# Sturm counts by signs of leading minors, two halves in one operand, in place of pivots

**Profile.** One profiled execution on the slowest core, in us unless ns is written; L12 is line 12 of the kernel. 1 busy time (PEld: TensorE's weight loads), 2 busy tenths in 40 slices (PEclk: granted clock), 3 DMA queues, 4 the chain that ended last, 5 costly groups with the idle time before them and its releaser, 6 DMA issues.

```text
span 699.0 us, 13951 instructions; the slowest of 8 cores (696.5 to 699.0 us)
## 1 busy us (share of the span) xinstructions
PE 400.2 (57%) x2444; PEld 320.5 (46%) x2444; DVE 630.2 (90%) x4706; ACT 247.9 (35%) x965; POOL 283.0 (40%) x1166
## 2 busy tenths in 40 slices
PE   4999776766555443332235000003765599999995
PEld 3887665655444333221124000002643477777774
DVE  6778999999999999999997999999989588888883
ACT  1222211333333433333322122002993155455542
POOL 1665555666665555555530001000433044444441
PEclk9999999999999999999999999999995599999997
DMA  5000000000000000000000000000230012111221
GB/s 96 1 2 2 0 2 0 3 1 1 3 2 1 2 1 3 1 1 2 2 0 1 0 1 3 12 0 29 72 103 12 0 30 57 57 58 57 62 72 38
DMA packets 9404, 13.87 MB, mean 20 GB/s; under 512 B 2666, under 2 KB 3298, under 8 KB 9315
## 3 DMA queue, kind: packets, MB, share of 16 engines
q1 hardware_dynamic: 9315, 12.97, 6.8%
HBM read 9.03 MB, written 3.93 MB: 19 GB/s over the span
## 4 chain that ended last, share of the span: by engine, by line
DVE 64%; PE 26%; issue 6%; ACT 2%; POOL 1%; DMA 1%; POOLq 0%; DVEq 0%; SPq 0%; ACTq 0%
PE bank L2342 10%; DVE yv L1180 3%; DVE bank L1171 2%; DVE F L1213 2%; DVE Qs L567 2%; DVE Qs L572 2%; DVE rq L558 2%; DVE bank L1164 2%; DVE bank L1201 2%; PE bank L2407 2%; DVE rq L564 2%; DVE q L1218 2%; DVE qg L1232 2%; DVE lf L951 2%; PE bank L2173 2%
## 5 line engine op out<-in xcount | busy, mean ns | idle before, releaser
L2198 PE MATMUL bank<-F,yv 119*119 119x2 f32 (+58 forms) x236 | 42.8, 250 | 103.9 <-DVE yv L1180 102.2
L1805 ACT ACTIVATE sq<-bank 119x1 f32<-119x1 f32 (+58 forms) x118 | 19.5, 165 | 228.6 <-PE bank L2190 228.6
L2198 PEld LDWEIGHTS bank<-F,yv 119*119 119x119 f32 (+58 forms) x236 | 32.6, 192 | 125.0 <-DVE yv L1180 125.0
L2173 PE MATMUL bank<-C,F 118*118 118x118 f32 (+58 forms) x236 | 53.4, 322 | 40.3 <-DVE F L1208 39.7
L2097 POOL TENSOR_TENSOR prn<-pr,rsum 128x512 f32<-128x512 f32 x32 | 33.2, 1057 | 55.8 <-DVE rsum L1715 55.8
L2173 PEld LDWEIGHTS bank<-C,F 118*118 118x118 f32 (+58 forms) x236 | 32.2, 191 | 50.0 <-DVE F L1208 48.6
L2181 PE MATMUL bank<-C,F 118*118 118x118 f32 (+58 forms) x236 | 51.4, 313 | 0.0
L2004 POOL TENSOR_TENSOR colp<-LQ,RPS 118x1 f32<-118x1 f32 (+58 forms) x117 | 21.9, 187 | 71.7 <-ACT RPS L1767 71.6
L2194 PE MATMUL bank<-F,LQ 119*119 119x1 f32 (+58 forms) x236 | 40.5, 240 | 0.0
L2211 PE MATMUL bank<-C,cols 118*118 118x1 f32 (+58 forms) x234 | 40.3, 240 | 0.1
L1775 ACT ACTIVATE RXS<-bank,qg 118x118 f32<-118x118 f32 (+58 forms) x118 | 35.5, 301 | 12.5 <-DVE qg L1232 11.4
(11 more groups left out here) (572 smaller groups left out, 1718.0 us busy)
## 6 DMA issues: line engine op xcount, KB each, us to landing
xin<-in_x_dram SPq DMA_DIRECT2D x16, 240.0 KB, 3.0
xres<-in_x_dram SPq DMA_DIRECT2D x16, 240.0 KB, 3.0
out_dram<-res SPq DMA_DIRECT2D x16, 240.0 KB, 2.6
w_sb<-in_L_gnn_W_dram SPq DMA_DIRECT2D x2, 256.0 KB
C<-consts_dram SPq DMA_DIRECT2D x1, 326.0 KB, 4.2
gwb<-in_L_gnn_g_w_dram SPq DMA_DIRECT2D x1, 60.0 KB
thb<-in_L_gnn_th_w_dram SPq DMA_DIRECT2D x1, 60.0 KB
phb<-in_L_gnn_ph_w_dram SPq DMA_DIRECT2D x1, 60.0 KB
```

The source lines that it names most:

```text
L2173: mm(bank[0][0:n, 0:n], spread(F[0:n, 3 * k + 4:3 * k + 5], n), ident[0:n, 0:n], start=True, stop=True).then_inc(s_row, 1)
L2198: mm(bank[4][0:m, k:k + 129:128], spread(yv[0:m, k:k + 1], m), F[0:m, 3 * k + 2:3 * k + 4], start=True, stop=True).then_inc(s_dy, 1)
```

**Starting point.**

| what | value |
|---|---|
| time, median of 3 runs (lowest to highest) | 701.38 us (701.04 to 701.53) |
| the profiled execution: its own time | 700.8 us |
| the profiled execution: span of its slowest core | 699.0 us |
| VectorE (DVE) busy | 630.2 us, 90% of the span |
| TensorE matmuls (PE) busy | 400.2 us, 57% |
| ScalarE (ACT) busy | 247.9 us, 35% |
| chain of work that ended last, by engine | DVE 64%, PE 26%, issue 6% |
| VectorE busy from 383 to 395 us / from 433 to 468 us | 12.00 of 12 us / 34.93 of 35 us |

**Task.**

```python
degv = A.sum(axis=0) + A.sum(axis=1) - jnp.diagonal(A)
dinv = degv ** (-0.5)
Ln = dinv[:, None] * (jnp.diag(degv) - A) * dinv[None, :]     # 120 x 120, float32
_, U = jnp.linalg.eigh(Ln)                                    # all 120 eigenvectors, with LAPACK's signs
agg = jnp.einsum('vn,bvd->bnd', U, features)                  # features: relu(layernorm(x)), 128 x 120 x 512
h = relu(agg @ W1 + b1)
out = h @ W2 + b2
...                                                           # an attention block with pooling on out, giving z
x = x + jnp.einsum('nv,bvd->bnd', U, z) + z
```

**Patch.**

`counts` stays for call 1. For call 2, `minors` takes its place in both loops. It computes the leading principal minors from both ends; the forward and the backward half lie in one operand of 2 x `tried` elements. A step has two products and a sum instead of two reciprocals and two multiply-adds. At every fifth row the sum is multiplied by a bounded reciprocal of the row before, so that the numbers keep their size. Signs are compared at the end: flags for negative minors, then flags for a change of sign from row to row, then the same sum over rows. The couplings (squares of the off-diagonal entries, negated) are kept twice, for both directions, in `NC`. The number of hand-overs in a loop changes with it: two in an ordinary step and three at a fifth row, where each step of before had four.

```diff
--- before.py
+++ after.py
@@ -42,6 +42,9 @@
 TRIED_MOST = max(TRIED_FIRST, TRIED, TRIED_LAST)
 REFINE, LEAF_REFINE = (1, 3), 2
 RUN = 15
+HALF_N = N // 2
+MINORS = 5
+COUPLED = 1e-13
 RUNS = N // RUN
 EPS = 2.0 ** -24
 LN_EPS = 1e-5
@@ -198,6 +201,10 @@
         nE2 = sb("nE2", P, N)
         sg = sb("sg", P, TRIED_MOST)
         Qs = sb("Qs", P, N * TRIED_MOST)
+        FL = sb("FL", P, N // MINORS * (MINORS + 1) * TRIED_MOST)
+        NC = sb("NC", P, 2, HALF_N)
+        mt = sb("mt", P, 3, 2, TRIED_MOST)
+        mr = sb("mr", P, 2, 2, TRIED_MOST)
         Qu = sb("Qu", P, LEAF * TRIED_LAST)
         Qc = sb("Qc", P, LEAF * TRIED_LAST)
         DD = sb("DD", P, 2, N)
@@ -520,6 +527,10 @@
                 yield
                 ch.mark(TS(nE2[:, 0:n], nE2[:, 0:n], -1.0, -1e-30, ALU.mult, ALU.add))
                 yield
+                if call == 2:
+                    ch.wait()
+                    ch.mark(TS(NC[:, 0, :], nE2[:, 0:HALF_N], -COUPLED, None, ALU.min))
+                    ch.mark(TS(NC[:, 1, 1:HALF_N], nE2[:, HALF_N + 1:N][:, ::-1], -COUPLED, None, ALU.min))
                 ch.wait()
                 ch.mark(TT(tmp, a, rad, ALU.add))
                 yield
@@ -589,6 +600,67 @@
                     ch.wait()
 
 
+                def minors(tried):
+
+                    Q = Qs[:, 0:N * tried].rearrange("p (g i k) -> p g i k", g=2, k=tried)
+                    flat = Qs[:, 0:N * tried].rearrange("p (b r) -> p b r", b=N // MINORS)
+                    flags = FL[:, 0:N // MINORS * (MINORS + 1) * tried].rearrange("p (b r) -> p b r", b=N // MINORS)
+                    here, ahead = flags[:, :, tried:(MINORS + 1) * tried], flags[:, :, 0:MINORS * tried]
+                    by_q = mt[:, 0, :, 0:tried]
+                    by_e = mt[:, 1, :, 0:tried], mt[:, 2, :, 0:tried]
+                    over, held = mr[:, 0, :, 0:tried], mr[:, 1, :, 0:tried]
+                    both = mt[:, 1:3, 0, 0:tried]
+
+                    def coupling(i):
+                        return NC[:, :, i].unsqueeze(2).broadcast_to([P, 2, tried])
+
+                    for g, rows in ((0, a[:, 0:HALF_N]), (1, a[:, HALF_N:N][:, ::-1])):
+                        ch.mark(TT(Q[:, g], by_shift(rows, HALF_N, tried), by_row(sg[:, 0:tried], HALF_N, tried), ALU.subtract))
+                        yield
+                    ch.mark(dve.memset(flags[:, :, 0:tried], 0.0))
+                    for i in range(1, HALF_N):
+                        begins, after_begin, more = i % MINORS == 0, i % MINORS == 1, i + 1 < HALF_N
+                        ch.wait()
+                        ch.mark(TT(by_q, Q[:, :, i, :], Q[:, :, i - 1, :], ALU.mult))
+                        if begins:
+                            ch.mark(dve.reciprocal(over, Q[:, :, i - 1, :]))
+                        elif more:
+                            ch.mark(TT(by_e[(i + 1) % 2], Q[:, :, i - 1, :], coupling(i + 1), ALU.mult))
+                        yield
+                        ch.wait(back=1 if begins or more else 0)
+                        ch.mark(TT(Q[:, :, i, :], by_q, coupling(i) if after_begin else by_e[i % 2], ALU.add))
+                        if begins:
+                            ch.wait(back=1)
+                            ch.mark(TS(held, over, 1e30, -1e30, ALU.min, ALU.max))
+                            yield
+
+                            ch.wait()
+                            ch.mark(TT(Q[:, :, i, :], Q[:, :, i, :], held, ALU.mult))
+                        yield
+                    ch.wait()
+                    ch.mark(TT(both, Q[:, 0, HALF_N - 2:HALF_N, :], Q[:, 1, HALF_N - 2:HALF_N, :], ALU.mult))
+                    yield
+                    ch.wait()
+                    ch.mark(STT(out=Q[:, 0, HALF_N - 1, :], in0=both[:, 0, :], scalar=nE2[:, HALF_N:HALF_N + 1],
+                                in1=both[:, 1, :], op0=ALU.mult, op1=ALU.add))
+                    yield
+                    ch.wait()
+                    ch.mark(TS(here, flat, 0.0, None, ALU.is_lt))
+                    yield
+                    middle_ = FL[:, (N // 2 // MINORS * (MINORS + 1) - 1) * tried:N // 2 // MINORS * (MINORS + 1) * tried]
+                    last_ = FL[:, (N // MINORS * (MINORS + 1) - 1) * tried:N // MINORS * (MINORS + 1) * tried]
+                    ch.wait()
+                    ch.mark(TT(middle_, middle_, last_, ALU.not_equal))
+                    yield
+                    ch.wait()
+                    ch.mark(TT(flat, here, ahead, ALU.not_equal))
+                    yield
+                    ch.wait()
+                    ch.mark(dve.tensor_reduce(cnt[:, 0:tried], shifted(Qs, N, tried).rearrange("p i k -> p k i"), AX, ALU.add))
+                    yield
+                    ch.wait()
+
+                counted_by = counts if call == 1 else minors
                 ch.wait()
                 ch.mark(TS(wk, w, 1.0 / (N * TRIED_FIRST + 1), None, ALU.mult))
                 yield
@@ -596,7 +668,7 @@
                 ch.mark(TS(sg[:, 0:TRIED_FIRST], spread, wk, lo, ALU.mult, ALU.add))
                 yield
                 ch.wait()
-                yield from counts(TRIED_FIRST)
+                yield from counted_by(TRIED_FIRST)
                 below = shifted(Qs, n, TRIED_FIRST)
                 ch.mark(TT(below, by_row(cnt[:, 0:TRIED_FIRST], n, TRIED_FIRST), by_shift(index[:, 0:n], n, TRIED_FIRST), ALU.is_le))
                 yield
@@ -622,7 +694,7 @@
                 ch.mark(TS(sg[:, 0:TRIED], frac[:, 0:TRIED], wk, lo, ALU.mult, ALU.add))
                 yield
                 ch.wait()
-                yield from counts(TRIED)
+                yield from counted_by(TRIED)
                 ch.mark(TS(cnt[:, 0:TRIED], cnt[:, 0:TRIED], row_no, None, ALU.subtract))
                 yield
                 ch.wait()
```

**After the run.** Run time went down by 1.5%.

The changed kernel takes 690.43 us (median of 4 runs, 690.16 to 690.75), against 701.39 us (701.04 to 701.53) for the kernel before in the same comparison: a ratio of 0.9845, 95% interval 0.9828 to 0.9862, or 10.96 us less. Of all executions told of here, one of the four of the kernel before with the sweeps out of its loops was slow (724.28 us, one die at a granted clock of 0.93 instead of 0.97), and its median is that of the other three.

The account below looks back on a forecast made before the run. The prediction took VectorE alone to set the time in the two loops. About 5 us gained in steps went back on flags; sweep stalls (5 to 8) and the wait (2 to 3) made about 8 us: 693.3 us, range 688.5 to 698.5.

Parts of the forecast that it names:

- steps of the two loops: First and second loop of call 2: cheaper steps, 29 us instead of 31 and 31 instead of 34, about 5 us gained.
- wait on ScalarE: First loop: sweeps begin some 3 us later, so most of VectorE's 4.32 us wait goes, 2 to 3 us gained.
- sweep parts in the loops: Both loops: half the parts fall in the new step's 0.11 us stall, hiding half of their 17 us, 5 to 8 us.
- flags, passes and the rest around the loops: Around both loops: extra flag pass, clearing of flags, comparison in the middle and split first pass cost together about 5 us.
- The bound: Both loops: VectorE alone sets the time, never resting but for one wait on ScalarE; everything behind needs their result.
- The 705 us: Both loops: strided or broadcast operations run slower, sweeps hide nothing; 0.1 us more in each of 118 steps; slower, chance 0.11.

**Why the prediction was right on the sum, and where its terms were off.**

The main cause: the 11 us come from the other sequence that runs between the operations of the loops, the late sweeps, and not from cheaper arithmetic. A wait of 4.32 us on ScalarE fell away, and sweep parts now stand where a step waits for its own sum, which is worth 7.3 us. With the sweeps taken out of the loops the changed kernel took 715.95 us and the kernel before 714.43. With the arithmetic kept and the sweeps' parts moved out of the stalls, the changed kernel took 697.71 us instead of 690.43. With the old arithmetic and only a later start of the sweeps, the kernel took 696.06 us instead of 700.73. The three, -4.67, -7.28 and +1.52, add up to -10.43 us of the 10.96 measured; the 0.53 us left are less than the 0.66 us between the two medians of the kernel before that they are taken against (701.39 and 700.73).

The pure loops, timed with the sweeps out of them, turn the traces into a sum of four terms. Each `yield` hands VectorE to one part of the sweeps, and the hand-overs give the number of parts: before, 15 came ahead of the first loop and 236 in it, and parts begin after 52, which puts 199 parts in the first loop and 5 in the second; after, 16 and 129 put 93 in the first and 108 in the second.

| term | predicted | from the traces | how |
|---|---|---|---|
| steps of the two loops | -5 us | -4.0 us | 31.40 to 29.71 and 34.29 to 31.97 us alone |
| wait on ScalarE | -2 to -3 us | -4.3 us | 4.32 us before, none after |
| sweep parts in the loops | -5 to -8 us | -8.2 us | 15.9 + 1.3 us before, 3.65 + 5.4 us after |
| flags, passes and the rest around the loops | about +5 us | +5.8 us | +0.34 +0.32 +1.96 +0.12 +0.68 +2.34 |
| sum | about -8 us | -10.7 us | |

The terms of the right column are differences of stretches of the same two timelines, so they must add up to the whole; what tests them are the three comparisons above.

Point by point:

- The bound. It was said that VectorE alone sets the time in the two loops and that all behind needs its result. That held: the 10.72 us gained by the start of `factors` show in the end, 10.96 us by the medians.
- The steps. About 5 us were to be gained in the steps of the loops; it was 4.0. 0.45 us at 32 elements and an estimated 0.42 at 20 were measured as 0.45 and 0.42 to 0.43. The renewed step, every fifth one, was put at about 0.8 us; it takes 0.83 at 20 elements. At 32 it takes 0.93 us (451.82 to 452.75). So the second loop alone is 32.0 us and not 31, and what the pivots alone cost there is 34.29. That is the 0.58 us for each of 59 steps that was said; but the stretch from 431.97 to 467.61 us, to which that figure was put with a few sweep parts included, makes 0.60.
- The passes. Flags and passes were to take about 5 us; with the rest around the loops they took 5.8. The pass that finds changes of sign was priced at 2.16 and 1.4 us and takes 2.16 and 1.39. The fear that strided flags or broadcast operands run slower was not borne out: the flag pass takes 1.16 us, as its contiguous predecessor did, and the products 0.17 to 0.19. The 705 us named for that case add 0.1 us for each of 118 steps to the forecast, and leave out the 5 to 8 us that sweeps hiding nothing would have added.
- The wait. This is the term that left its stated size furthest, 2 to 3 us against 4.3: the sweeps were to begin some 3 us later and to leave part of the 4.32 us. They begin 4.0 us later, and their way from the first part to the use of the first square root is longer as well (4.4 us, 378.86 to 383.24, where it was about 3.3), since a hand-over comes less often. ScalarE was done at 382.59, so all of the wait went, with 0.65 us to spare. That it was pure loss is shown by the kernel before with its sweeps begun 33 hand-overs later and nothing else changed: 4.67 us less.
- The stalls. It was said that the new step stalls behind its sum, that half of the parts fall there and that half of their 17 us is hidden, 5 to 8 us. That held: a part costs 0.080 us with the pivots (15.9 us on 199) and 0.039 and 0.050 with the minors (3.65 us on 93, 5.4 on 108); with the hand-overs moved off the stall it costs 0.075 and 0.086 again (36.64 less 29.71, 41.31 less 31.97). The place accounts for 7.2 of the 8.2 us; the term lay just above the upper end of what was said.

So the mechanism was as forecast and the sizes were partly off. The terms as stated add up to 7 to 11 us, 9 in the middle, where the forecast took 8. Against the middles of its terms the wait brought 1.8 us more and the parts 1.7 more, the steps brought 1.0 less and the flags cost 0.8 more. These errors cancel in part, and to that extent the nearness of the sum is luck. The time lies 2.9 us under the point and within the range.

Counting instructions alone would have misled. The Trainium skill, page "VectorE: DVE Perf Modes", section "Rules for kernel authors", advises for chained VectorE operations to minimise their count, not the semaphores. Here the count does not tell the time: a loop with 199 instructions instead of 237, 16% fewer, is only 5% shorter (29.71 against 31.40 us), because the operation that waits for the one before it starts 0.21 us after it and one that does not wait after 0.10 us; and the same instructions with the hand-overs elsewhere took 7.3 us more.

**What to carry to other kernels.**

In a chain of short dependent operations, look at where the engine stands still, not at the number of operations: another sequence handed in at that place is nearly free, and the same sequence handed in one or two operations earlier pays in full (7 us here). When a change alters how often one sequence hands over to another, work out anew when the other begins, what it then asks of other engines and where it ends; here a single start number was worth 4.7 us. To see what a new algorithm itself is worth, time it with everything that is interleaved taken out, in both kernels.

**What the runs showed of the hardware.**

A wait on one's own result is the price of a short VectorE operation: at 20 elements a product that waits for the sum before it starts 0.21 us after it, at 32 elements 0.23, while two products that do not wait for each other start 0.10 and 0.11 us apart, though each lasts 0.18 to 0.19. The Trainium skill, page "VectorE: DVE Perf Modes", section "The DRAIN you can't avoid", reports for eight copies in a row that a semaphore after each costs nothing over one after the last. For operations this short the traces here differ: waiting doubles the distance between starts.

A reciprocal grows faster with its operand than a product does: with two halves in one operand it takes 0.27 us at 20 elements and 0.34 at 32, the product 0.18 and 0.19. The renewed steps, which hold a reciprocal, feel the wider operand most: 0.83 us at 20 elements and 0.93 at 32, where an ordinary step takes 0.42 to 0.43 and 0.45.
